# A hand-ordered attention and product-key kernel on eight cores: its order of work written anew, and the rounded upper part of the similarities made by GpSimd

## The chip, the cores and the metric

One Trainium2 chip; the kernel runs on all 8 cores, each with two of the 16 batches and no exchange between them. The metric is the device time in microseconds (us) of the slowest core.

## What is computed

For x (16, 256, 128) and a context (16, 64, 128):

```python
x = x + attention(layernorm(x), ctx, ctx)        # 16 heads of 8, softmax over 64 keys
x = x + peer(layernorm(x))                       # product-key layer, below

def peer(x):
    x_norm = x * rsqrt(mean(x * x) + EPS) * norm_w
    q = (x_norm @ wq).reshape(B, T, 8, 2, 128)
    sim = einsum('bthpd,hkpd->pbthk', q, keys)   # 8 heads, 2 sides, 32 keys each
    s1, i1 = top_k(sim[0], 16); s2, i2 = top_k(sim[1], 16)
    # the best 16 of the 16 x 16 sums s1 + s2 choose 16 of 1024 experts
    final_scores, pk = top_k(all_scores, 16)
    hidden = gelu(einsum(x_norm, expert_down[final_idx])) * relu(final_scores)
    return einsum(hidden, expert_up[final_idx])
```

## The kernel before

A core has 512 rows of x, in four tiles (t = 0 to 3) of 128 rows; tiles 0 and 1 belong to one batch, 2 and 3 to the other. Five engines run their own lists of calls, written out by hand at the end of each engine's block: TensorE at L476, ScalarE (ACT) at L612, GpSimd (POOL) at L716, VectorE (DVE) at L867, and SyncE for most transfers. Each engine takes its list strictly in order and waits on semaphores, so the lists are the schedule. Each product in PSUM has a bank by hand in PLACES; `claim` makes TensorE wait until the bank's last holder is drained, and KEEP_WARM (L77) says how many matmuls of zeros are put ahead of a product once its bank is free.

For each tile the work is this. Attention: VectorE takes mean and variance, GpSimd makes the inverse root (`inverse_root`, L652: an addition of eps, L657, and a power, L660), VectorE scales, TensorE turns and projects to q and scores (L350, L359), VectorE finds and subtracts the peaks, TensorE turns the scores, ScalarE takes the exponential, TensorE multiplies with v (`attend`, L383), VectorE divides, and `project_out` (L394) makes the projection (L398) and adds x and the bias by a second matmul (L400). Then the second layer norm, its turn (L406), and the similarities, one matmul of 512 columns (L412), of 8 heads x 2 sides x 32 keys.

Routing: ScalarE copies the similarities out of PSUM twice: `copy_sims` (L581) in fp32 to `sims`, `copy_high` (L584, L587) in fp32r, the rounded upper part, to half of `sims_hl`. GpSimd's `split` (L668) subtracts the two and writes the lower part to the other half. TensorE turns both (`turn_sims`, L414) and ScalarE copies that to `simsT`. Beside it VectorE's `sort` (L804, two halves of 4 heads a tile) takes the best 8 of each list, GpSimd's `pair_cands` (L675) makes candidate sums, and `find_best` (L823) finds the 16th best sum of each head.

Experts: for each of 4 x 8 heads TensorE spreads the similarities to all 1024 sums (`pair`, L439, two banks), ScalarE's `find_below` (L599, L603) marks those below the 16th best, TensorE adds a great negative number there (`lower`, L449), and the rest is summed over the heads into `kept`: mostly by VectorE's `add_kept` (L839, L849), 24 heads in all, and by ScalarE's `keep` (L606) for the 8 of ACT_HEADS: one each of tiles 0 and 1, and three each of 2 and 3, whose second and third go to another buffer (`kept_more`, L211) and are added by GpSimd (`add_more`, L707, L714). Then TensorE turns the sum (`turn_kept`, L458), `gate` (L857, L860) multiplies it with the gelu of `hidden` (L429), `mix` (L468) multiplies with the up matrix, and `finish` (L862) adds the residual. The pairs of banks are four slots.

ScalarE holds one table of functions at a time; the load of the table with gelu stands ahead of the first gelu in its list (L597), the first load at L538.

In the order before, tile 2 goes ahead of tile 1 and OUT_ORDER is (0, 2, 1, 3). The diff touches the lists, PLACES and KEEP_WARM, `inverse_root` and `variance`, `project_out`, `sort`, `kept_more` and `place_free` (L509).

Of the kernel before, what the change touches and what calls it, by code (L numbers as in the profile page):

```python
# [25 lines left out]
EPS = 1e-5  # L26
RH, NK, TOP = 8, 32, 16
# [21 lines left out]
ACT_HEADS = ((1,), (1,), (1, 5, 6), (1, 5, 6))  # L49
# [65 lines left out]
PLACES.update({("pairs", *at): b for at, b in {
# [3 lines left out]
    (3, 6): 2, (3, 7): 6}.items()})  # L119
PLACES.update({("kept", *at): b for at, b in {  # L120
    (0, 0): 5, (0, 1): 2, (1, 0): 5, (1, 1): 2, (2, 0): 2, (2, 1): 4, (3, 0): 5, (3, 1): 4}.items()})
PLACES.update({("out", *at): b for at, b in {
    (0,): 3, (1,): 3, (2,): 4, (3,): 2}.items()})
PLACES.update({("lowered", *name[1:]): b for name, b in list(PLACES.items()) if name[0] == "pairs"})
WARM_BANK = BANKS - 1


def xattn_peer_kernel(nc, x, for_kv_in, for_q_in, for_out_in, wqT_in, keysT_in, downT_in, up_in, spread_in, out):
    with ExitStack() as stack:
# [62 lines left out]
        xnT = sb("xnT", [P, TILES, P])  # L192

# [55 lines left out]
        xn_ready = sems("xn_ready")  # L249
        sims_ready = sems("sims_ready")  # L250
# [26 lines left out]
        def _(pe):  # L277
# [447 lines left out]
        def _(dve):  # L725
# [113 lines left out]
            def add_kept(t, h):  # L839
# [96 lines left out]
```

## Time and profile before

| what | us |
|---|---|
| time, median of 2 runs | 97.71 (97.49 to 97.93) |
| the profiled execution, its own time | 97.58 |
| its span, slowest core (core 2) | 95.8 |
| spans of the other cores | 94.5 to 95.7 |
| busy in that span: TensorE matmul | 88.3 (92%) |
| VectorE | 77.7 (81%) |
| ScalarE | 66.6 (70%) |
| GpSimd | 45.3 (47%) |

The profiled time has 1.8 us around the span. "Busy" is the time in which an instruction ran on the engine; matmuls are pipelined, and their ends are modelled.

### The profile page before, as it was taken

Reading aid. Unit: us, or ns where it says so; the run is one execution under the profiler, and the core shown is the slowest. Engines: PE = TensorE matmul, PEld = TensorE weight load, DVE = VectorE, ACT = ScalarE, POOL = GpSimd, SP = SyncE. Lnnn points to the kernel's source line nnn. Section 1 sums busy time; section 2 is a strip of 40 time slices with the busy share of each in tenths; the row PEclk is TensorE's granted clock in tenths of the full one; section 3 lists DMA queues with packets and bytes.
Section 4 is the critical chain, followed back from the end, with each engine's and each line's share of the span. In section 5 each row is a group of like instructions: output and inputs, shape, how many; then the busy total and the mean of one; then the engine's idle time right before and its main releaser. Section 6 shows DMA issues by size and latency. Waiting matters only on the chain.

```text
span 95.8 us, 1910 instructions; the slowest of 8 cores (94.5 to 95.8 us)
## 1 busy us (share of the span) xinstructions
PE 88.3 (92%) x563; PEld 60.6 (63%) x569; DVE 77.7 (81%) x298; ACT 66.6 (70%) x99; POOL 45.3 (47%) x118
## 2 busy tenths in 40 slices
PE   5978899999999899779999999999999979999990
PEld 2335586759997638557679799673444326578890
DVE  0347999848977599979999999999788987999941
ACT  5212431677916799989799999999999997872000
POOL 1248350305887003678748898799809009000000
PEclk9999999999995799999999999999999999999999
DMA  1989985000000000000000000000000000000011
GB/s 35 239 239 310 274 279 166 0 0 0 3 7 0 0 0 3 3 0 0 0 7 3 0 0 0 27 0 7 0 0 0 0 3 0 0 0 0 27 33 29
DMA packets 2026, 4.06 MB, mean 42 GB/s; under 512 B 224, under 2 KB 1376, under 8 KB 1888
## 3 DMA queue, kind: packets, MB, share of 16 engines
q1 hardware_dynamic: 1728, 3.28, 11.9%
q0 software_dynamic: 144, 0.52, 1.8%
q10 hardware_dynamic: 144, 0.13, 0.5%
q8 instruction: 5, 0.08, 0.3%
q14 instruction: 5, 0.04, 0.1%
HBM read 3.67 MB, written 0.26 MB: 41 GB/s over the span
## 4 chain that ended last, share of the span: by engine, by line
PE 53%; DVE 30%; issue 5%; ACT 5%; DMA 3%; POOL 2%; DVEq 0%; POOLq 0%
DVE probsT L849 10%; PE psum L439 9%; PE psum L449 7%; PE psum L383 7%; PE psum L468 6%; DVE cands_rest L831 5%; PE psum L369 4%; PE psum L412 3%; PE psum L458 3%; DVE sorted L810 3%; DVE best L835 3%; DMA x_in<-in_x 3%; PE psum L359 3%; PE psum L289 2%; ACT below L603 2%
## 5 line engine op out<-in xcount | busy, mean ns | idle before, releaser
L603 ACT ACTIVATE below<-psum,best 128x1024 bf16<-128x1024 f32 x32 | 34.5, 1124 | 3.1 <-PE psum L439 2.6
L849 DVE SCALAR_TENSOR_TENSOR probsT<-psum,probsT 128x1024 f32<-128x1024 f32 x24 | 28.9, 1218 | 2.7 <-PE psum L449 0.8
L439 PE MATMUL psum<-spread,simsT 128*128 128x512 f32 x64 | 24.3, 472 | 0.2 <-DVE probsT L849 0.2
L449 PE MATMUL psum<-below,below_ident 128*128 128x512 bf16 x58 | 18.1, 386 | 0.6 <-issue 0.2
L439 PEld LDWEIGHTS psum<-spread,simsT 128*128 128x128 f32 x64 | 11.4, 198 | 5.5 <-DVE probsT L849 2.1
L672 POOL TENSOR_TENSOR sims_hl<-sims,sims_hl 128x512 fp32r<-128x512 f32 x4 | 5.1, 1274 | 10.7 <-ACT sims_hl L587 6.8
L449 PEld LDWEIGHTS psum<-below,below_ident 128*128 128x128 bf16 x64 | 4.6, 101 | 7.0 <-ACT below L603 4.1
L429 PEld LDWEIGHTS psum<-xnT,downT 128*128 128x128 f32 x64 | 8.2, 192 | 0.7 <-ACT simsT L592 0.2
L429 PE MATMUL psum<-xnT,downT 128*128 128x128 f32 x64 | 8.6, 277 | 0.0
L383 PEld LDWEIGHTS psum<-v_blocks,probsT 128*128 128x128 f32 x64 | 8.1, 194 | 0.5 <-issue 0.3
L289 PE MATMUL psum<-zeros 128*128 128x512 bf16 x21 | 7.3, 394 | 0.9 <-DVE probsT L849 0.5
L468 PEld LDWEIGHTS psum<-up,geluT 128*128 128x128 f32 x64 | 7.6, 192 | 0.6 <-DVE geluT L860 0.3
L468 PE MATMUL psum<-up,geluT 128*128 128x128 f32 x64 | 7.9, 277 | 0.0
L383 PE MATMUL psum<-v_blocks,probsT 128*128 128x18 f32 x64 | 7.7, 256 | 0.0
L831 DVE MATCH_REPLACE8 cands_rest<-best,cands 128x87 f32<-128x87 f32 x32 | 7.1, 234 | 0.0
L657 POOL TENSOR_SCALAR var_eps<-mean_var 128x1 f32<-128x1 f32 x8 | 1.5, 190 | 11.8 <-DVE mean_var L736 11.6
L714 POOL TENSOR_TENSOR probsT<-probsT,wqT 128x1024 f32<-128x1024 f32 x2 | 4.8, 2376 | 4.7 <-ACT wqT L610 4.6
L810 DVE MAX8 sorted<-sims 128x8 f32<-128x32 f32 x64 | 6.6, 177 | 0.2 <-ACT sims L581 0.2
L783 DVE TENSOR_REDUCE peak<-psum 128x8 f32<-128x512 f32 x8 | 5.2, 684 | 1.9 <-PE psum L359 1.9
L714 POOL TENSOR_TENSOR probsT<-probsT,scores 128x1024 f32<-128x1024 f32 x2 | 4.8, 2381 | 2.9 <-ACT probsT L610 2.9
L562 ACT ACTIVATE probsT<-psum 128x512 f32<-128x512 f32 x8 | 4.7, 597 | 1.8 <-PE psum L369 1.8
L860 DVE TENSOR_TENSOR geluT<-psum,geluT 128x512 f32<-128x512 f32 x8 | 5.4, 680 | 0.5 <-PE psum L458 0.5
(87 smaller groups left out, 159.7 us busy)
## 6 DMA issues: line engine op xcount, KB each, us to landing
wqT<-in_wqT SPq DMA_DIRECT2D x1, 1024.0 KB, 8.7
downT<-in_downT SPq DMA_DIRECT2D x1, 512.0 KB, 9.6
up<-in_up SPq DMA_DIRECT2D x1, 512.0 KB, 10.7
spread<-in_spread POOLq DMA_DIRECT2D x1, 512.0 KB, 4.9
x_in<-in_x SPq DMA_DIRECT2D x2, 128.0 KB, 3.6
keysT<-in_keysT SPq DMA_DIRECT2D x1, 256.0 KB, 5.9
out<-y_out SPq DMA_DIRECT2D x4, 64.0 KB, 1.5
for_kv<-in_for_kv SPq DMA_DIRECT2D x1, 195.5 KB, 3.1
```

The source lines that it names most:

```text
L289: pe.matmul(bank(b), zeros[:], zeros[:].unsqueeze(1).to_broadcast([P, BANK // P, P]), start=True, stop=True)
L383: mm = pe.matmul(ps[:, c * w:(c + 1) * w], probsT[:, t, s, n * P:(n + 1) * P], v_blocks[:, t // BATCH_TILES, c, :, :].rearrange("p a d -> ...
L429: mm = pe.matmul(ps[:, n * P:(n + 1) * P], downT[:, c * P:(c + 1) * P], xnT[:, t, :], start=True, stop=True)
L439: mm = pe.matmul(ps[:, s * BANK:(s + 1) * BANK], simsT[:, t, h, :], spread[:, s * BANK:(s + 1) * BANK], start=True, stop=False, skip_group ...
L449: mm = pe.matmul(bank(b + s), below_ident[:], below[:, b // 2, s * BANK:(s + 1) * BANK], start=False, stop=True, skip_group_check=True)
L468: mm = pe.matmul(bank(PLACES["out", t])[:, 0:D], geluT[:, t, s, n * P:(n + 1) * P], up[:, HALF_CHUNKS * s + n, :], start=(s == 0 and n == ...
L603: nc.scalar.activation(below[:, p.bank // 2, :], p.ps[:], ACT.Relu, scale=-1.0, bias=best[:, t, h, TOP - 1:TOP]).then_inc(below_ready[p.ba ...
L714: nc.gpsimd.tensor_tensor(kept(t), kept(t), kept_more(t, n), ALU.add).then_inc(kept_summed[t], 1)
L810: k = step(nc.vector.max(sorted8[:, t, h, s, :], sims[:, t, h, s, :]))
L831: reached[t, h] = step(nc.vector.match_replace(cands_rest[:, h, :], best[:, t, h, 0:MAX8], cands[:, t, h, EDGE:CANDS], 0.0))
L849: ins = nc.vector.scalar_tensor_tensor(kept(t), p.ps[:], 0.0, kept(t), ALU.max, ALU.add)
L860: nc.vector.tensor_tensor(geluT[:, t, s, :], p.ps[:], geluT[:, t, s, :], ALU.mult).then_inc(p.done, 1)
```

## The change

1. All four lists, the banks, KEEP_WARM, ACT_HEADS (the same number a tile) and DVE_LAST are written anew. The tiles go in the order 0, 1, 2, 3.
2. The upper part of the similarities is a copy by GpSimd, `pool_high`, from `sims` in SBUF, for all four tiles. `copy_high` is called no more. `split` follows it in GpSimd's list, and `sort` waits for the upper part no more.
3. ScalarE's list has `switch`, a gelu of one column, ahead of the first `find_below`; `copy_y(0)` stands ahead of the three set-up activations.
4. The matmul that adds x and the bias, `add_x`, is a call of its own ahead of the projection and its wait.
5. For the first and the second norm of tile 0, eps is added by VectorE and not by GpSimd.
6. `kept_more` has buffers of its own.
7. KEEP_WARM has 22 matmuls of zeros in other places, where it had 21.

What the diff adds for RAW_TILES, HALF_SIMS and DIRECT, which are empty, is not run and not shown. The new lists stand where their engine's block has them: TensorE's begins with `warm_up()`, ScalarE's with `copy_y(0)`, GpSimd's with `inverse_root(0, 0)`, VectorE's with `norm_in(0)`; of the first two only the stretches that the prediction speaks of are shown.

```diff
-ACT_HEADS = ((1,), (1,), (1, 5, 6), (1, 5, 6))
+ACT_HEADS = ((0,), (0,), (0, 1, 5), (0, 1, 5))
-DVE_LAST = (7, 0, 0, 2)
-OUT_ORDER = (0, 2, 1, 3)
+DVE_LAST = (6, 4, 6, 6)
+OUT_ORDER = (0, 1, 2, 3)
+HIGH_ON_POOL = (0, 1, 2, 3)
+EPS_ON_DVE = ((0, 0), (1, 0))
...
 KEEP_WARM = {
+    ('attnT', 3): 1, ('hidden', 2, 0): 1, ('kept', 2, 0): 3, ('norm', 3): 1, ('pairs', 0, 1): 2, ('pairs', 1, 3): 3,
+    ('pairs', 2, 5): 1, ('pairs', 3, 6): 1, ('probs', 0, 0): 1, ('scores', 0, 0): 3, ('simsT', 1, 0): 1,
+    ('simsT', 3, 0): 1, ('v', 1): 1, ('y', 1): 2,
...
         def kept_more(t, n):
-            return scores[:, t].rearrange("p s e -> p (s e)") if n == 1 else wqT[:, 8 * (t % 2):8 * (t % 2) + 8].rearrange("p c d -> p (c d)")
+            return scores[:, t].rearrange("p s e -> p (s e)") if n % 2 else kept_even[:, t, :]
...
+            def add_x(t):
+                ps = claim("proj", t)
+                pe.wait_ge(x_biased[t], 1)
+                pe.matmul(ps[:, 0:D], ident, x_bias[:, t, :], start=True, stop=False, skip_group_check=True)
             def project_out(t):
-                ps = claim("proj", t)
+                ps = bank(PLACES["proj", t])
                 pe.wait_ge(for_out_loaded, 16)
                 was_read("attnT", t)
-                pe.matmul(ps[:, 0:D], attnT[:, t, :], woT, start=True, stop=False, skip_group_check=True)
-                pe.wait_ge(x_biased[t], 1)
-                give(pe.matmul(ps[:, 0:D], ident, x_bias[:, t, :], start=False, stop=True, skip_group_check=True),
-                     "proj", t)
+                give(pe.matmul(ps[:, 0:D], attnT[:, t, :], woT, start=False, stop=True, skip_group_check=True), "proj", t)
...
+            warm_up(); project_k(0); project_v(0); turn_y(0); project_k(1); project_q(0); score(0); turn_y(1)
...
+            turn_scores(1, 1); turn_norm(0); score(3); similarities(0); turn_scores(2, 0); attend(1, 0); attend(1, 1)
+            turn_scores(2, 1); turn_scores(3, 1); turn_scores(3, 0); attend(2, 0); turn_sims(0, 0); attend(3, 0)
+            turn_attn(1); pair(0, 3); add_x(1); project_out(1); attend(3, 1); pair(0, 0); attend(2, 1); hidden(0, 0)
+            lower(0, 0); turn_norm(1); add_x(2); lower(0, 3); turn_attn(2); similarities(1); pair(0, 2)
...
+            lower(2, 6); pair(3, 7); lower(3, 2); pair(3, 6); lower(3, 7); turn_kept(2, 0); lower(3, 6)
+            turn_kept(2, 1); mix(2, 0); turn_kept(3, 0); turn_kept(3, 1); mix(2, 1); mix(3, 0); mix(3, 1)
...
         def place_free(engine, t, n):
-            if n > 1 and t >= 2 and len(ACT_HEADS[t - 2]) > n:
-                engine.wait_ge(kept_summed[t - 2], n)
+            if n > 2:
+                engine.wait_ge(kept_summed[t], n - 2)
...
+            def switch():
+                nc.scalar.activation(gelu_set[:], norm_w, ACT.Gelu)
...
+            copy_y(0); set_up(); copy_q(0); copy_y(1); copy_y(2); copy_q(1); exps(0, 0); exps(0, 1); copy_q(2)
+            copy_attn(0); copy_y(3); copy_folded(); exps(1, 0); copy_q(3); copy_sim_w(); copy_norm(0); copy_x1(0)
+            exps(1, 1); copy_sims(0); exps(2, 0); exps(2, 1); exps(3, 1); exps(3, 0); copy_simsT(0, 0); copy_attn(1)
+            switch(); find_below(0, 0); find_below(0, 3); copy_x1(1); copy_norm(1); keep(0, 0); copy_attn(2)
...
+            find_below(1, 5); copy_simsT(3, 1); gelu(0, 1); keep(2, 5); find_below(3, 0); find_below(1, 6); keep(3, 0)
+            find_below(1, 4); find_below(3, 1); find_below(2, 3); keep(3, 1); find_below(3, 5); find_below(2, 2)
+            find_below(2, 7); keep(3, 5); find_below(2, 4); find_below(3, 3); find_below(3, 4); find_below(2, 6)
...
+            def pool_high(t):
+                pool.wait_ge(sims_ready[t], 1)
+                nc.gpsimd.tensor_copy(sims_hl[:, t, :, 0, :], sims[:, t].rearrange("p h s k -> p h (s k)")).then_inc(high_ready[t], 1)
...
+            inverse_root(0, 0); inverse_root(0, 1); inverse_root(0, 2); inverse_root(0, 3); set_up(); add_bias(0)
+            load_spread(); inverse_root(1, 0); add_bias(1); add_bias(2); pool_high(0); split(0); pair_cands(0, 0)
+            pair_cands(0, 1); inverse_root(1, 1); add_bias(3); pool_high(1); inverse_root(1, 2); split(1)
+            pair_cands(1, 0); pool_high(2); split(2); pair_cands(2, 0); pair_cands(1, 1); inverse_root(1, 3)
+            pair_cands(2, 1); pool_high(3); split(3); pair_cands(3, 0); pair_cands(3, 1); add_more(2, 1)
+            add_more(2, 2); add_more(3, 1); add_more(3, 2)
...
             def sort(t, q):
-                dve.wait_ge(high_ready[t], 1)
+                if t not in HIGH_ON_POOL:
+                    dve.wait_ge(high_ready[t], 1)
...
+            norm_in(0); scale_in(0); norm_in(1); block_k(0); norm_in(2); norm_in(3); block_k(1); scale_in(1)
+            scale_in(2); find_peak(0, 0); find_peak(0, 1); shift_scores(0, 0); block_v(0); shift_scores(0, 1)
+            scale_in(3); block_v(1); find_peak(1, 0); find_peak(1, 1); shift_scores(1, 0); shift_scores(1, 1)
+            divide(0); find_peak(2, 0); find_peak(2, 1); norm_attended(0); shift_scores(2, 1); scale_attended(0)
+            shift_scores(2, 0); find_peak(3, 1); find_peak(3, 0); shift_scores(3, 1); shift_scores(3, 0); sort(0, 0)
+            divide(1); sort(0, 1); find_best(0, 0); norm_attended(1); divide(3); divide(2); scale_attended(1)
+            find_best(0, 1); add_kept(0, 3); norm_attended(2); sort(1, 1); sort(1, 0); add_kept(0, 2)
+            scale_attended(2); add_kept(0, 1); add_kept(0, 4); find_best(1, 0); add_kept(0, 7); sort(2, 0)
+            add_kept(0, 5); sort(2, 1); add_kept(0, 6); find_best(2, 0); norm_attended(3); add_kept(1, 2)
+            scale_attended(3); find_best(1, 1); add_kept(1, 1); find_best(2, 1); sort(3, 0); sort(3, 1)
+            add_kept(1, 7); add_kept(1, 3); find_best(3, 0); gate(0, 0); add_kept(1, 5); gate(0, 1); find_best(3, 1)
+            finish(0); add_kept(1, 6); add_kept(1, 4); gate(1, 0); add_kept(2, 3); gate(1, 1); finish(1)
+            add_kept(2, 2); add_kept(2, 7); add_kept(2, 4); add_kept(3, 3); add_kept(3, 4); add_kept(2, 6)
+            add_kept(3, 2); add_kept(3, 7); gate(2, 0); add_kept(3, 6); gate(2, 1); gate(3, 0); gate(3, 1); finish(2)
+            finish(3)
```

## Rows read from the trace of the kernel before

**Rows 1.** The cores' spans and granted clocks
```profile
core 2: 95.8 us, clock 0.982
...
core 3: 94.6 us, clock 1.000
```

**Rows 2.** Chain that ended last, by engine, from the page
```profile
PE 53%; DVE 30%; issue 5%; ACT 5%; DMA 3%; POOL 2%; DVEq 0%; POOLq 0%
```

**Rows 3.** Busy by stage: length, PE, PEld, DVE, ACT, POOL, clock, DMA share, GB/s
```profile
34.00:48.40 14.40, 13.14 (x71) 8.43 (x71) 13.14 (x47) 13.28 (x23) 8.54 (x25) 1.00 0.00 1
...
48.40:67.40 19.00, 18.75 (x124) 14.38 (x126) 18.38 (x129) 18.79 (x28) 16.11 (x46) 1.00 0.02 6
...
67.40:89.56 22.16, 21.00 (x104) 11.73 (x105) 19.55 (x19) 17.81 (x18) 6.41 (x3) 1.00 0.00 0
```

**Rows 4.** The chain's first steps: start us, length us, what
```profile
5.12 0.20 POOL var_eps L657
...
5.39 0.56 POOL rstd L660
...
9.10 1.00 DVE peak L783 x2
```

**Rows 5.** ACT timeline, first similarities: start us, length us, idle before
```profile
21.54 0.60 ACT L587 ACTIVATE sims_hl<-psum 128x512 fp32r<-128x512 f32 x1 [0.72 <-PE psum L412]
...
22.04 0.59 ACT L581 ACTIVATE sims<-psum 128x512 f32<-128x512 f32 x1
```

**Rows 6.** VectorE timeline, first similarities, same columns
```profile
22.66 0.85 DVE L810 MAX8 sorted<-sims 128x8 f32<-128x32 f32 x8 [0.15 <-ACT sims L581]
...
26.99 0.50 DVE L828 MAX8 best<-cands 128x8 f32<-128x38 f32 x4 [0.69 <-POOL cands L705]
```

**Rows 7.** ACT timeline around the gelu table load
```profile
28.06 0.28 ACT L566 ACTIVATE attnT<-psum 128x128 f32<-128x128 f32 x1 [1.59 <-PE psum L392]
...
39.44 1.28 ACT L597 ACT_TABLE_LOAD   x1
...
40.74 0.60 ACT L597 ACTIVATE geluT<-psum 128x512 f32<-128x512 f32 x1
```

**Rows 8.** Clock of core 2 in one stretch, columns as in rows 3
```profile
30.00:32.00 2.00, 1.75 (x5) 1.05 (x5) 1.97 (x17) 1.11 (x1) 0.74 (x2) 0.50 0.00 0
```

**Rows 9.** Groups of instructions by line and shape
```profile
L603 ACT ACTIVATE below<-psum,best 128x1024 bf16<-128x1024 f32 x32 | 34.5, 1124 | 3.1 <-PE psum L439 2.6 <-DVE best L835 0.4
...
L849 DVE SCALAR_TENSOR_TENSOR probsT<-psum,probsT 128x1024 f32<-128x1024 f32 x24 | 28.9, 1218 | 2.7 <-PE psum L449 0.8 <-POOL probsT L714 0.5 <-DVE probsT L849 0.5
...
L672 POOL TENSOR_TENSOR sims_hl<-sims,sims_hl 128x512 fp32r<-128x512 f32 x4 | 5.1, 1274 | 10.7 <-ACT sims_hl L587 6.8 <-ACT sims L581 3.9
...
L400 PE MATMUL psum<-x_bias,for_q 128*128 128x128 f32 x8 | 1.8, 312 | 0.0
...
L644 POOL COPY v_blocks<-for_kv 128x16 f32<-128x16 f32 x2 | 0.3, 206 | 0.0
```

**Rows 10.** VectorE timeline from the first summed head to the end
```profile
34.00 3.87 DVE L849 SCALAR_TENSOR_TENSOR probsT<-psum,probsT 128x1024 f32<-128x1024 f32 x3
...
37.79 0.83 DVE L810 MAX8 sorted<-sims 128x8 f32<-128x32 f32 x8
...
39.01 2.54 DVE L849 SCALAR_TENSOR_TENSOR probsT<-psum,probsT 128x1024 f32<-128x1024 f32 x2
...
65.53 0.49 DVE L828 MAX8 best<-cands 128x8 f32<-128x38 f32 x4
...
67.41 1.21 DVE L849 SCALAR_TENSOR_TENSOR probsT<-psum,probsT 128x1024 f32<-128x1024 f32 x1
...
69.14 2.36 DVE L849 SCALAR_TENSOR_TENSOR probsT<-psum,probsT 128x1024 f32<-128x1024 f32 x2 [0.52 <-POOL probsT L714]
...
93.58 0.29 DVE L865 TENSOR_TENSOR y_out<-psum,x 128x128 f32<-128x128 f32 x1 [1.50 <-PE psum L468]
```

**Rows 11.** GpSimd timeline, first instruction behind the last candidates
```profile
64.21 2.38 POOL L714 TENSOR_TENSOR probsT<-probsT,scores 128x1024 f32<-128x1024 f32 x1
```

More of the change, by code:

```diff
@@ L26 @@
 EPS = 1e-5
+EPS_STEPS = ((1.0, EPS), (1.0 + EPS, EPS * EPS))
 RH, NK, TOP = 8, 32, 16
@@ new lines, in _ @@
+            lower(0, 7); pair(1, 0); lower(0, 5); turn_sims(1, 1); pair(0, 6); lower(1, 0); hidden(1, 0); lower(0, 6)
+            turn_sims(2, 0); turn_sims(2, 1); pair(1, 2); turn_attn(3); hidden(2, 0); pair(1, 1); add_x(3)
+            project_out(3); lower(1, 2); pair(2, 1); lower(1, 1); turn_norm(3); pair(2, 0); similarities(3)
+            lower(2, 1); lower(2, 0); hidden(3, 1); hidden(3, 0); pair(1, 7); pair(1, 3); turn_sims(3, 0); lower(1, 7)
+            pair(2, 5); lower(1, 3); pair(1, 5); turn_sims(3, 1); hidden(0, 1); turn_kept(0, 0); lower(2, 5)
@@ L612, in _ @@
             load()
-            set_up(); copy_y(0); copy_q(0); copy_y(1); copy_q(1); copy_y(2); copy_q(2); exps(0, 0); exps(0, 1)
-            copy_attn(0); copy_y(3); copy_folded(); exps(2, 0); copy_q(3); copy_sim_w(); copy_norm(0); exps(1, 1)
-            copy_x1(0); copy_high(0); copy_sims(0); exps(2, 1); exps(3, 0); exps(1, 0); copy_simsT(0, 0); exps(3, 1)
-            copy_simsT(0, 1); copy_attn(2); find_below(0, 1); find_below(0, 0); keep(0, 1); find_below(0, 4)
-            copy_norm(2); find_below(0, 2); copy_x1(2); copy_sims(2); copy_high(2); find_below(0, 6); find_below(0, 3)
@@ L618, in _ @@
-            copy_attn(1); gelu(0, 1); copy_simsT(2, 0); copy_simsT(2, 1); find_below(0, 5); find_below(0, 7)
-            copy_x1(1); copy_norm(1); gelu(2, 1); copy_attn(3); copy_sims(1); copy_high(1); find_below(2, 6)
-            gelu(1, 1); find_below(2, 5); keep(2, 6); gelu(0, 0); keep(2, 5); copy_x1(3); copy_simsT(1, 1)
-            copy_norm(3); copy_simsT(1, 0); find_below(2, 1); gelu(1, 0); copy_high(3); copy_sims(3); find_below(1, 1)
-            gelu(2, 0); keep(2, 1); copy_simsT(3, 0); copy_simsT(3, 1); find_below(1, 3); gelu(3, 1); keep(1, 1)
@@ new lines, in _ @@
+            copy_sims(2); gelu(2, 1); find_below(1, 0); copy_simsT(1, 1); find_below(0, 6); keep(1, 0)
+            copy_simsT(2, 0); copy_simsT(2, 1); copy_attn(3); gelu(1, 0); find_below(1, 2); find_below(1, 1)
+            gelu(2, 0); find_below(2, 1); copy_norm(3); copy_x1(3); find_below(2, 0); copy_sims(3); keep(2, 1)
+            keep(2, 0); gelu(3, 1); gelu(3, 0); find_below(1, 7); find_below(1, 3); copy_simsT(3, 0); find_below(2, 5)
+            find_below(1, 5); copy_simsT(3, 1); gelu(0, 1); keep(2, 5); find_below(3, 0); find_below(1, 6); keep(3, 0)
@@ L835, in find_best, with keep_direct @@
                     nc.vector.max(best[:, t, h, MAX8:TOP], cands_rest[:, h, :]).then_inc(cut_ready[q][t], 1)
+                direct = [h for h in heads if h in DIRECT[t]]
+                if direct:
+                    hs = slice(direct[0], direct[-1] + 1)
+                    dve.wait_ge(cut_ready[q][t], HALF_HEADS // 2)
+                    k = step(nc.vector.tensor_scalar(above[:, t, hs], best[:, t, hs, TOP - 1], 0.0, None, ALU.max))
+                    for h in direct:
+                        floors[t, h] = k
+            def keep_direct(t, h):
+                p = product(dve, "pairs", t, h)
+                n = ACT_HEADS[t].index(h)
+                place_free(dve, t, n)
+                dve.wait_ge(dve_step, floors[t, h])
+                nc.vector.scalar_tensor_tensor(kept_more(t, n) if n else kept(t), p.ps[:], above[:, t, h:h + 1], p.ps[:],
+                                               ALU.is_ge, ALU.mult).then_inc(p.done, 1)
+            floors = {}
             summed, added = {}, []
@@ L871, in _ @@
-            scale_attended(0); find_peak(3, 0); shift_scores(3, 0); find_peak(3, 1); sort(0, 0); shift_scores(3, 1)
-            divide(2); sort(0, 1); find_best(0, 0); divide(1); norm_attended(2); find_best(0, 1); divide(3)
-            scale_attended(2); add_kept(0, 0); add_kept(0, 4); add_kept(0, 2); sort(2, 1); add_kept(0, 6)
-            add_kept(0, 3); norm_attended(1); sort(2, 0); scale_attended(1); find_best(2, 1); add_kept(0, 5)
-            add_kept(0, 7); sort(1, 0); norm_attended(3); sort(1, 1); scale_attended(3); find_best(2, 0); gate(0, 0)
```

195 lines of the change are left out of this document (114 added, 81 removed), and 6 rows, old and new, of the table PLACES.

## The prediction, made before the changed kernel was run

> **What bounds the kernel now.** I read the cores' spans first. The slowest core shows a mean granted clock of 0.982 and 95.8 us; a core that kept 1.000 ended at 94.6 [rows 1]. The stretch at the lower level is early: 0.50 of the clock, the 1.2 GHz level, at 30 to 32 us [rows 8]. So some 1.2 us of the time before is one such stretch.
>
> Second, the chain that ended last: TensorE has 53% of it, VectorE 30%, ScalarE 5% [rows 2]. Third, the stages. In 34.0 to 48.4 us VectorE is busy 13.1 and ScalarE 13.3 of 14.4 us; in 48.4 to 67.4 TensorE, VectorE and ScalarE are all busy over 18.3 of 19.0, and GpSimd 16.1; in 67.4 to 89.56, where the last summed head ends, VectorE is busy 19.55 of 22.16 [rows 3]. No engine alone is the bound; VectorE is nearest to it from the first summed head at 34.0 on [rows 10], and so I count the change by VectorE's list: how early it starts, what is done by a given moment, and what idle time is left. Behind the last summed head stands a tail: three gates, 24 matmuls of mix, finish at 93.58 [rows 10].
>
> The sum is made against the profiled execution, 97.58 us of its own time, which is 0.13 below the median of 97.71.
>
> **The start.** Before, GpSimd served tile 1's inverse root ahead of tile 0's: tile 0's eps step is at 5.12, its power at 5.39 to 5.95, and the first peaks start at 9.10 [rows 4]. Now tile 0 is first, which takes away one such pair (0.20 and 0.56, with hops 0.9 us), and eps by VectorE swaps a 0.20 us step for one of the same order. `copy_y(0)` ahead of the set-up puts three short activations beside the q projection; three matmuls of zeros ahead of the first scores may cost 0.2. I take -1.0 us (bounds -1.2 and 0). Up to the first similarities TensorE has the same products as before, so the 1.0 should last until there.
>
> **ScalarE's upper part goes.** Before, `copy_high` of tile 0 at 21.54 stands ahead of `copy_sims` at 22.04 [rows 5], and sort starts at 22.66 [rows 6]. Without it the similarities are in SBUF at about 20.6 + 0.6 = 21.2. But VectorE now has both halves of tile 3's peaks and shifts ahead of sort: scores of tile 3 end near 19.5, four operations of 0.6, so sort(0,0) starts at about 22.0, with one shift (0.6 us) more behind it than before. On ScalarE four times 0.60 [rows 5] go, 2.4 us, and 2 of it in stages where ScalarE is full [rows 3].
>
> **GpSimd's copy comes.** No row shows such a copy. The nearest is the subtraction of the same size into the same tile, 1.274 us; the least is the copy of 16 columns, 0.206 [rows 9]. I take 1.27, the row of the same size, and keep 0.2 and 2.0 as bounds (it could contend with VectorE). For tile 0: copy 21.2 to 22.5, subtraction to 23.8, `pair_cands` as before 2.9 us, to 26.7. VectorE's find_best started at 26.99 after waiting 0.69 [rows 6]; now at 26.75. So copy and subtraction eat most of the lead, and VectorE is idle 1.5 us there, having done sort (1.22 [rows 10]) twice and a divide. The Trainium skill, "GPSIMD Engine Reference", section "When to use GPSIMD", calls one-input elementwise work there roughly line rate, and its section on performance has 769 ns for a best case of 512 elements; by that each copy would be 0.5 us shorter, find_best(0,0) would start at 26.25, and no later step of my walk would move, for GpSimd is early at each.
>
> **The gelu table.** Before, the load took 39.44 to 40.74, in ScalarE's full stage, and TensorE waited behind it [rows 7]. Now `switch` is behind `copy_attn(1)`, where ScalarE was idle: it had waited 1.59 us before 28.06 [rows 7]. In the walk the load ends near 27.8, pair(0,0) is there at 28.6, so it costs nothing; if that cover is gone it costs its 1.3 us again. The Trainium skill, "ScalarE: Activation LUTs", section "What ACT_TABLE_LOAD costs", adds a drain of about 1380 ns to the 1283 ns. The trace doesn't bear that out: load and the gelu behind it take 1.30 us from start to start [rows 7]; with the drain the load would end at 29.1, 0.5 us late for the first mark.
>
> **add_x, buffers, zeros.** `add_x` ahead takes one fp32 matmul of 0.22 to 0.31 [rows 9] off each path from projection to norm: 0.2 us for tile 1, nothing where VectorE isn't waiting. Own buffers for `kept_more` take away waits that no row shows as late: 0. One matmul of zeros more: 0.2 at most, in gaps.
>
> **VectorE's walk.** Costs: sort 1.22, find_best 1.88, a summed head 1.2, gate 0.6 [rows 10], norms with divide about 0.5. From 26.75: find_best(0,0) to 28.6; norm_attended(1), divide(3), divide(2), which waits for attend(2,1), scale_attended(1) to 30.3; find_best(0,1) to 32.15; the first summed head at 32.25, where ScalarE's keep(0,0) is just done. Before it is 34.00 [rows 10]: -1.75.
>
> By 48.3 us the old list had, since its first head, 7 heads, 2 sorts and a find_best. The new list's order, with marks at 1.0 us each on ScalarE (1.12 [rows 9], overlapping the next by 0.1) and each wait followed, gives 7 heads, 4 sorts (of tiles 1 and 2) and a find_best: two sorts, 2.4 us, ahead. The next stretch holds five find_bests, two sorts, five heads and two gates, 19.7 us, so the last find_best, (3,1), ends at 68.05, where before it ended at 67.41 [rows 10]. Then 12 heads are left where 14 were: 2 x 1.2 = 2.4 less 0.65 later, 1.75 ahead, and a fourth finish costs 0.2. GpSimd in the same walk finishes pair_cands(3,1) at 64.0, 2.2 us before VectorE asks for it.
>
> In the last stage the old list has 2.6 us of idle time [rows 3], of it 0.52 for GpSimd's add_more at 69.14 [rows 10]. In the new list keep(2,5) and keep(3,5) come well ahead of the remaining marks, the sums by GpSimd are ready at 68.7 and 76.7, and add_kept(2,3) and (3,3) ask at 71.3 and 77. ScalarE, 2 us lighter, ends its marks some 3 us sooner. I take 0.9 us of the idle time as gone; the walk itself has none, but TensorE and ScalarE were as full as VectorE before, so I don't believe that.
>
> Tail: again gates, 24 matmuls and finish, 4 us as before. Sum: -1.75 + 0.2 - 0.9 = -2.4, so 97.58 - 2.4 = **95.2 us**. The clock stretch stays in this sum.
>
> **Rivals.**
> (a) *GpSimd's queue becomes the bound.* Place: 34 to 67 us. For: it is already busy 16.1 of 19.0 us in 48.4 to 67.4 [rows 3], four copies of 1.27 are 5.1 us, pool_high(3) and split(3) stand ahead of both pair_cands of tile 3, and copy_simsT, behind split, holds up ScalarE's list. Against: in 34.0 to 48.4 it has 5.9 us idle, and my walk leaves 2.2 us. Price: if every copy falls on its path, the last cands, before just ahead of 64.21 [rows 11], come at 64.2 + 5.1 - 1.0 = 68.3; find_best(3,1) ends at 70.2, 12 heads of 1.2 against 14 still to come: 70.2 - 67.4 - 2.4 = +0.4, so 98.0; with ScalarE held up behind it as well, a second copy's time for each of the last two tiles, 100.5. It decides against the change once the copies make cands late by over 4.6 us (2.2 of slack and 2.4 of gain).
> (b) *The gain is given back in the last stage.* Its three engines are busy 21.0, 19.55 and 17.8 of 22.16 us [rows 3]; the new order could run them in turn with four slots, so that VectorE waits after each head. Then only the start stays: 97.58 - 1.0 = 96.6. Also a table load that isn't hidden comes out here.
> (c) *The clock falls for longer.* Six attends now stand close together, with only one pair among them, and core 2 fell behind just such work. Another stretch costs what the one before did, 1.2 [rows 1]: 96.4.
> (d) *No stretch at the lower clock, and the walk holds without idle time.* 95.2 - 1.2 - 0.7 = 93.3, and 94.0 with the first alone.
>
> **Chances.** Forecast 0.40; (a) 0.16, two fifths of it over 2% slower; (b) 0.19; (c) 0.12; (d) 0.13. Two per cent, about what a measurement of this kernel can tell from no change, is 95.76 and 99.66. Faster by over 2%: most of the forecast's 0.40 (0.34), all of (d), a quarter each of (b) and (c): 0.56. Slower by over 2%: 0.07 from (a), 0.05 from a long stretch of the clock behind (b): 0.12. The rest, 0.32, is within. The range leaves out the worst of (a) and the best of (d): 93.2 to 97.9.
>
> **What would show it.** In the profile after: first peaks near 8.1; ScalarE with 96 instructions for 99 and no `copy_high`, the table load near 26.5 in idle time; a GpSimd copy of 128x512, near 1.3 us; find_best(0,0) at 26.8, the first head at 32.3; VectorE idle not over 2 us between 34 and 67; the last find_best ending near 68 with 12 heads behind it; under 2 us of idle time in the last stage before the tail. The forecast is wrong if VectorE waits for cands or TensorE for simsT by microseconds (a), if the last stage shows more idle time than 2.6 (b), or if the span of a core at clock 1.000 is not below 94.6.

## The result, and the profile after

Against the kernel before, the changed kernel's time has a ratio of 0.9885 (95% interval 0.9836 to 0.9934): 1.15% faster, where 95.2 against 97.71 us, 2.6%, was forecast. The comparison leaves out executions in which one die is disturbed or which are over 1.5% above the fastest of their kernel, and here that hides something: over all 27 executions the median is 98.59 us (95.88 to 99.23), over all 26 of the kernel before 98.19, so by the medians the change is 0.4 us slower. The spread of the cores explains both.

The spans of the profiled execution, 98.97 us of its own time:

```profile
core 0: 93.7 us, clock 1.000
core 1: 93.3 us, clock 1.000
...
core 4: 95.4 us, clock 1.000
core 5: 97.2 us, clock 1.000
```

Four of its eight cores are shown. One is at 93.7 us and one at 93.3, below the 94.6 of a core at full clock before [rows 1], but core 4 has 95.4 and core 5 has 97.2, all at a mean granted clock of 1.000. It is the same in the other executions: of 28 with spans listed, 224 cores, 153 lie below 94.9 us, 36 at 94.9 to 96.3, 24 above 96.3 (to 97.3), and 11 show a lowered mean clock. The slowest of eight sets the time, so only 3 of the 28 executions have all their cores below 94.9. What the early part of TensorE looks like on cores 0, 4 and 5 (start, length, group, and the wait ahead of it; L322 and L305 are matmuls of zeros, L375 the first scores):

```profile
0.99 3.59 PE L322 MATMUL psum<-zeros 128*128 128x512 bf16 x8 [0.99 <-POOL zeros L791]
...
5.59 0.33 PE L359 MATMUL psum<-for_q,y 128*128 128x128 f32 x1
...
6.67 0.81 PE L305 MATMUL psum<-zeros 128*128 128x512 bf16 x3
7.41 0.71 PE L375 MATMUL psum<-k_blocks,qT 32*128 32x256 f32 x8
```

```profile
0.98 3.60 PE L322 MATMUL psum<-zeros 128*128 128x512 bf16 x8 [0.98 <-POOL zeros L791]
...
7.07 1.49 PE L305 MATMUL psum<-zeros 128*128 128x512 bf16 x3
8.49 1.24 PE L375 MATMUL psum<-k_blocks,qT 32*128 32x256 f32 x8
9.66 0.90 PE L305 MATMUL psum<-zeros 128*128 128x512 bf16 x2
...
10.62 0.38 PE L305 MATMUL psum<-zeros 128*128 128x512 bf16 x1
```

```profile
0.99 3.60 PE L322 MATMUL psum<-zeros 128*128 128x512 bf16 x8 [0.99 <-POOL zeros L791]
...
7.72 1.49 PE L305 MATMUL psum<-zeros 128*128 128x512 bf16 x3
9.14 1.24 PE L375 MATMUL psum<-k_blocks,qT 32*128 32x256 f32 x8
...
13.34 0.47 PE L305 MATMUL psum<-zeros 128*128 128x512 bf16 x1
```

On these three cores the eight zeros at the start are alike to 0.01 us, 3.59 or 3.60 us for eight, that is 0.45 each: the lower level, 1.2 GHz. On three others TensorE rose while they ran. Core 6:

```profile
0.99 3.24 PE L322 MATMUL psum<-zeros 128*128 128x512 bf16 x8 [0.99 <-POOL zeros L791]
```

On core 0 the next three zeros take 0.81 us together, the upper level, and the turn of y at 5.59 is at it already (0.33 us, 0.45 on core 4). On core 4 the same three take 1.49 us, and the eight products of the first scores 1.24 instead of 0.71; a single zero is back at 0.38 us only at 10.62. On core 5 one at 13.34 is still between. And yet the granted clock of these stretches reads 1.00 (core 5, columns as in rows 3):

```profile
7.00:10.00 3.00, 2.86 (x14) 1.35 (x13) 1.60 (x7) 0.88 (x5) 2.67 (x9) 1.00 0.98 292
10.00:13.00 3.00, 3.00 (x14) 1.27 (x11) 2.57 (x6) 0.49 (x2) 1.09 (x2) 1.00 0.97 324
```

So the time is lost in the first 13 us on some cores, and nothing of it shows in the mean clock. VectorE on core 0, which rose early:

```profile
8.18 1.29 DVE L877 TENSOR_REDUCE peak<-psum 128x8 f32<-128x512 f32 x2 [0.36 <-PE psum L375]
...
22.04 0.83 DVE L904 MAX8 sorted<-sims 128x8 f32<-128x32 f32 x8
...
26.29 0.50 DVE L923 MAX8 best<-cands 128x8 f32<-128x38 f32 x4 [1.38 <-POOL cands L780]
...
32.39 1.22 DVE L961 SCALAR_TENSOR_TENSOR probsT<-psum,probsT 128x1024 f32<-128x1024 f32 x1
...
67.59 2.54 DVE L961 SCALAR_TENSOR_TENSOR probsT<-psum,probsT 128x1024 f32<-128x1024 f32 x2
70.94 0.69 DVE L972 TENSOR_TENSOR geluT<-psum,geluT 128x512 f32<-128x512 f32 x1 [0.81 <-PE psum L494]
...
74.61 0.29 DVE L977 TENSOR_TENSOR y_out<-psum,x 128x128 f32<-128x128 f32 x1 [1.25 <-PE psum L504]
75.47 1.22 DVE L961 SCALAR_TENSOR_TENSOR probsT<-psum,probsT 128x1024 f32<-128x1024 f32 x1 [0.57 <-PE psum L485]
77.15 8.64 DVE L961 SCALAR_TENSOR_TENSOR probsT<-psum,probsT 128x1024 f32<-128x1024 f32 x7 [0.46 <-DVE probsT L961]
...
91.45 0.29 DVE L977 TENSOR_TENSOR y_out<-psum,x 128x128 f32<-128x128 f32 x1 [1.49 <-PE psum L504]
```

The first peaks start at 8.18 (9.10 in [rows 4]), sort of tile 0 at 22.04 (22.66 in [rows 6]), find_best at 26.29 (26.99), the first summed head at 32.39 (34.00 in [rows 10]), and behind the last find_best, which ends at 67.40, stand 12 heads, where 15 stood behind 67.41. From 70.1 to 77.15 VectorE is then idle four times: 0.81 for the turned sum of tile 1, 1.25 for its mix, 0.57 for a lowered product, and 0.46. Finish starts at 91.45 (93.58).

The rows of before are those of core 2, which had the stretch at the lower level at 28 to 34 us. Core 0 after is better held against a core of before that had none and whose x landed at the same time (3.43 us, 3.40 on core 0 after), core 4:

```profile
8.38 0.71 PE L359 MATMUL psum<-k_blocks,qT 32*128 32x256 f32 x8 [0.29 <-ACT qT L557]
...
32.65 3.87 DVE L849 SCALAR_TENSOR_TENSOR probsT<-psum,probsT 128x1024 f32<-128x1024 f32 x3
...
66.08 1.21 DVE L849 SCALAR_TENSOR_TENSOR probsT<-psum,probsT 128x1024 f32<-128x1024 f32 x1
...
92.25 0.29 DVE L865 TENSOR_TENSOR y_out<-psum,x 128x128 f32<-128x128 f32 x1 [1.50 <-PE psum L468]
```

| us | before, core 4 | after, core 0 | gain | gain forecast |
|---|---|---|---|---|
| first scores | 8.38 | 7.41 | 0.97 | 1.0 |
| first summed head | 32.65 | 32.39 | 0.26 | 1.75 |
| last find_best ends, heads behind it | 66.08, 15 | 67.40, 12 | | |
| finish | 92.25 | 91.45 | 0.8 | 2.4 |

So between cores that rose early and kept the full clock the change is worth 0.8 us. (The median span of the cores of the changed kernel below 94.9 is 93.8, that of the cores of before at full clock 94.6.)

The engines of core 0 by stage, and GpSimd's copy:

```profile
34.00:48.40 14.40, 13.87 (x84) 9.24 (x84) 14.16 (x72) 13.50 (x21) 10.12 (x29) 1.00 0.01 2
48.40:67.40 19.00, 18.37 (x111) 12.87 (x110) 18.73 (x106) 18.45 (x24) 16.27 (x44) 1.00 0.00 1
67.40:87.50 20.10, 18.30 (x95) 10.50 (x93) 16.59 (x19) 15.20 (x15) 5.68 (x3) 1.00 0.02 7
```

```profile
L747 POOL TENSOR_TENSOR sims_hl<-sims,sims_hl 128x512 fp32r<-128x512 f32 x4 | 5.1, 1280 | 0.4
...
L741 POOL CAST sims_hl<-sims 128x512 fp32r<-128x512 f32 x4 | 2.4, 612 | 8.9 <-ACT sims L636 8.9
```

VectorE is busy 14.16 of 14.40 and 18.73 of 19.00 us, against 13.14 and 18.38 [rows 3]; in the last stage the idle time is 3.5 of 20.1 (2.6 of 22.2). The copy takes 612 ns, half of the subtraction beside it. The table load now lies at 26.62 to 27.90 us, with 0.49 us of ScalarE's idle time still behind it.

### The profile page after: what moved, and what is told of

Its sections match the earlier page's. It is cut to its first block, busy times and chain, and to the rows that moved or that the text cites. A ratio compares the mean times of both kernels' runs of the same rounds, so it can differ in the third digit from the quotient of the medians.

```text
span 97.2 us, 1914 instructions; the slowest of 8 cores (93.3 to 97.2 us)
## 1 busy us (share of the span) xinstructions
PE 90.4 (93%) x570; PEld 61.4 (63%) x570; DVE 77.9 (80%) x300; ACT 65.8 (68%) x96; POOL 47.3 (49%) x120
## 3 DMA queue, kind: packets, MB, share of 16 engines
HBM read 3.67 MB, written 0.26 MB: 41 GB/s over the span
## 4 chain that ended last, share of the span: by engine, by line
DVE 39%; PE 38%; POOL 8%; issue 7%; DMA 4%; ACT 1%; SPq 0%; DVEq 0%; POOLq 0%
DVE probsT L961 21%; PE psum L504 6%; DVE cands_rest L926 5%; PE psum L305 4%; DMA for_kv<-in_for_kv 4%; PE psum L375 3%; PE psum L485 3%; PE psum L475 3%; DVE sorted L904 3%; DVE best L930 3%; PE psum L438 2%; PE psum L494 2%; PE psum L385 2%; PE psum L364 2%; DVE best L923 2%
## 5 line engine op out<-in xcount | busy, mean ns | idle before, releaser
L485 PE MATMUL psum<-below,below_ident 128*128 128x512 bf16 x64 | 18.6, 382 | 0.4 <-ACT below L673 0.3
L475 PEld LDWEIGHTS psum<-spread,simsT 128*128 128x128 f32 x64 | 10.6, 190 | 5.9 <-DVE probsT L961 3.0
L730 POOL TENSOR_TENSOR rstd<-var_eps,neg_half 128x1 f32<-128x1 f32 x8 | 4.5, 560 | 12.3 <-DVE var_eps L818 11.8
L305 PE MATMUL psum<-zeros 128*128 128x512 bf16 x22 | 8.5, 455 | 0.0
L741 POOL CAST sims_hl<-sims 128x512 fp32r<-128x512 f32 x4 | 2.4, 610 | 9.0 <-ACT sims L636 9.0
L596 ACT ACTIVATE yT<-psum 128x128 f32<-128x128 f32 x4 | 1.0, 277 | 7.6 <-PE psum L359 7.6
```

What stands on the lines that cost most here:

```text
L305: pe.matmul(bank(b), zeros[:], zeros[:].unsqueeze(1).to_broadcast([P, BANK // P, P]), start=True, stop=True)
L475: mm = pe.matmul(ps[:, s * BANK:(s + 1) * BANK], simsT[:, t, h, :], spread[:, s * BANK:(s + 1) * BANK], start=True, stop=h in DIRECT[t], s ...
L485: mm = pe.matmul(bank(b + s), below_ident[:], below[:, b // 2, s * BANK:(s + 1) * BANK], start=False, stop=True, skip_group_check=True)
```

## The experiments

The theory from these traces (A): the four matmuls of zeros that the old KEEP_WARM has ahead of the first k projection and the first turn of y, and the new one lacks, hold TensorE busy until it has risen; without them many cores stay at the lower level until 10 or 13 us. The rival (B): late transfers at the start, since x landed 0.9 us later on core 5 than on core 0.

**e1: the four zeros back.**

```diff
 KEEP_WARM = {
+    ('k', 0): 1, ('y', 0): 3,
```

> The changed kernel with four matmuls of zeros where the kernel before has them: one ahead of the first k projection, three ahead of the first turn of y. Theory A (the start: without these four, TensorE still runs at its lower level from 5 us on, in some cores until 10.4 us, in some until 13.4, and the slowest core sets the time): all spans between 93.5 and 94.6 us, the zeros cost at most 0.5 us, time 95.6 to 96.4, a ratio to the kernel before of 0.975 to 0.985, hardly any core at 95.5 or 97. Rival B (the late cores are made by late transfers, the zeros have no part in it): spans of 95.4 and 97 in as many cores as after, time 97 to 99.

97.18 us, ratio 0.9925 (0.9886 to 0.9963). The late cores are gone: the spans of the 80 cores of ten executions lie between 93.5 and 95.2, none at a lowered clock. But the zeros cost more than 0.5 us on some cores, where they run at the lower level and stand ahead of a turn of y whose input is ready (core 2):

```profile
5.88 1.34 PE L306 MATMUL psum<-zeros 128*128 128x512 bf16 x3
7.06 0.27 PE L360 MATMUL psum<-for_q,y 128*128 128x128 f32 x1
```

The three take 1.34 us and the turn starts at 7.06, where core 0 had it at 5.59 without them. The longest spans are some 0.5 us above those of e4 below; the times are 0.8 above, as in six of the ten executions the time is 2.0 to 2.8 us longer than the longest span, where it is 1.75 to 1.9 in e3 and e4. That part is not explained. A is right about the late cores and missed the price.

**e2: the kernel before without the four.**

```diff
-    ..., ('k', 0): 1, ..., ('y', 0): 3,
```

> The kernel before without those same four matmuls of zeros. Theory A: cores with spans 2 to 3.5 us above the others appear in most runs, time up by 1.5 to 3 us, ratio 1.01 to 1.03. Rival B: spans as before, ratio 0.995 to 1.005.

99.97 us, ratio 1.0163 (1.0073 to 1.0252). Its cores with a mean clock of 1.000 have spans of 95.9 to 96.9, where those of the kernel before beside it have 94.1 to 95.4; 23 of its 32 cores show a lowered clock, of the kernel before 38 of 120. Two things happen. Cores 1, 2 and 5 of the profiled execution stay at the lower level until 12 us or later, as the late cores after do until 10 or 13. The five others rise early and fall back. Core 6:

```profile
4.87 0.43 PE L330 MATMUL psum<-for_kv 128*128 128x64 f32 x2 [0.29 <-DMA for_kv<-in_for_kv]
...
6.80 0.56 PE L343 MATMUL psum<-for_q,y 128*128 128x128 f32 x2 [1.50 <-DVE y L740]
...
8.67 1.23 PE L359 MATMUL psum<-k_blocks,qT 32*128 32x256 f32 x8 [0.23 <-ACT qT L557]
```

TensorE is idle for 1.50 us where the three zeros had been, and the first scores take 1.23 us. Only this fall is on record. Core 6 at 7 to 13 us, and core 2 at 10 to 13, whose first scores take 1.23 us too:

```profile
7.00:10.00 3.00, 2.74 (x19) 1.56 (x18) 1.77 (x8) 0.81 (x3) 2.33 (x7) 0.70 0.93 279
10.00:13.00 3.00, 3.00 (x13) 1.99 (x14) 3.00 (x8) 0.90 (x3) 1.03 (x4) 0.50 0.98 320
```

```profile
10.00:13.00 3.00, 3.00 (x18) 1.58 (x11) 2.26 (x6) 0.54 (x2) 1.53 (x5) 1.00 0.92 326
```

The same four matmuls decide it in either order of the work. Late transfers alone, B, don't make a late core: x landed at 4.26 us on core 5 after, which was late, but at 4.47 on a core of e4 and at 4.82 on one of e9, which were not; and core 5 of e2 had it at 3.34 and was late. What picks the cores is open. After, the late ones were the three that had x last (3.67, 3.81 and 4.26); and up to 5 us TensorE was busy 4.01 us on core 0, which rose, and 4.02 on core 4, which did not.

**e3 and e4: other ways to hold TensorE busy.**

```diff
 KEEP_WARM = {                     # e3
+    ('k', 0): 2, ('k', 1): 1, ('q', 0): 1,
-WARM_UPS = 8                      # e4
+WARM_UPS = 10
```

> The changed kernel with four matmuls of zeros in other places of the start: two ahead of the first k projection, one ahead of the second, one ahead of the first q projection. Theory A: like the run with them in the old places, if what counts is that zeros run from 4.4 us to the first scores; spans 93.5 to 94.6, ratio 0.975 to 0.985. If the three in one block ahead of y count: late cores stay in part. Rival B: as after.

> The changed kernel with 10 instead of 8 matmuls of zeros at the very start, in one block, which ends near 5.4 us in place of 4.6. Theory A: TensorE is at its upper level when the k projections start in more cores than after, at a cost of up to 0.9 us to all: spans 94.3 to 94.8, few late ones, ratio 0.98 to 0.99. Rival B: every span 0.8 us up, late cores as after, ratio 0.995 to 1.01.

e3: 96.45 us, ratio 0.9835 (0.9789 to 0.9881), spans 93.3 to 94.6. e4: 96.34 us, 0.9829 (0.9773 to 0.9884), spans 93.6 to 94.6. Neither has one late core in 32. Core 4 of e4, on the row of zeros that took 1.49 us after:

```profile
0.99 4.45 PE L322 MATMUL psum<-zeros 128*128 128x512 bf16 x10 [0.99 <-POOL zeros L791]
5.23 0.53 PE L346 MATMUL psum<-for_kv 128*128 128x64 f32 x2
...
7.43 0.81 PE L305 MATMUL psum<-zeros 128*128 128x512 bf16 x3
8.17 0.71 PE L375 MATMUL psum<-k_blocks,qT 32*128 32x256 f32 x8
```

On core 4 the ten zeros end 0.9 us later than the eight, and all that follows starts some 0.8 us later than on core 0 of the changed kernel; but it is at the upper level when the first scores start, and so are the other seven cores (each takes 0.71 us for them). The changed kernel with two matmuls more is 1.7% faster than the kernel before.

Most of this is not a shorter way through the work. At the full clock the kernel before has a median span of 94.6 us and e4 and e9 have 94.3 and 94.1; the one execution of the kernel before, of the 29 whose cores are listed beside the experiments, in which no core shows a lowered clock took 96.80 us. The rest is that e4 and e9 have no core at a lowered clock, where the 28 other executions have one or more.

**The parts, one undone at a time, on e4 as the base.** For these there is no ratio to the kernel before, so they are held against the base, at 96.34 us in e4 and 96.41 where it was run once more, on another chip (e9). Its eight executions lie between 96.15 and 96.78. e5 to e8 ran on a third chip, without the base beside them, so differences of 0.3 us are not sure.

> The changed kernel with 10 warm-up matmuls once more, as the base beside the three others. Every theory: 96.2 to 96.5 us, spans of 93.6 to 94.6.

*e5: the upper part of the similarities back on ScalarE.*

```diff
-HIGH_ON_POOL = (0, 1, 2, 3)
+HIGH_ON_POOL = ()
-... copy_sims(t); ...             # ScalarE, each t
+... copy_sims(t); copy_high(t); ...
-... pool_high(t); ...             # GpSimd, each t
```

> From here on the base is the changed kernel with 10 warm-up matmuls, whose cores all start alike (ratio 0.983, 96.3 us). This one gives the upper part of the similarities back to ScalarE, right behind its other copy, for all four tiles. Theory (the copy by GpSimd frees 2 us of a full ScalarE stage and costs nothing, 0.61 us each on an engine that is early): ScalarE's marks of the last stage come 0.5 to 2 us later, spans up by 0.5 to 1.5 us, ratio 0.988 to 0.998. Rival (ScalarE has that room, as VectorE sets the pace up to 67 us): within 0.3 us, ratio 0.981 to 0.987.

96.88 us (96.83 to 97.28), 0.5 above the base, at the theory's lower end. GpSimd's copy is a gain in this order, but not where the theory had it: from the first sort to the last find_best VectorE takes 44.3 us (22.91 to 67.23, core 2), in e4 43.5 (22.81 to 66.30, core 4), and the last stage gives 0.3 back. With `HIGH_ON_POOL` empty `sort` waits for the upper part again, so ScalarE's relief and that wait are not told apart.

*e6: no early table load.*

```diff
-            switch(); find_below(0, 0); ...
+            find_below(0, 0); ...
```

> The base without switch, so that the table is loaded at gelu(0, 0), behind copy_attn(2). Theory: the 1.3 us fall into ScalarE's full stage, the similarities of tile 1 and the marks of tile 0 behind them come 1.3 us later; time up by 0.5 to 1.3 us, ratio 0.988 to 0.997. Rival (VectorE has a queue of work there and hides it): within 0.3 us.

97.50 us (97.45 to 97.51), 1.1 above the base: nearly the whole of the load. ScalarE:

```profile
29.48 2.12 ACT L673 ACTIVATE below<-psum,best 128x1024 bf16<-128x1024 f32 x2 [2.00 <-PE psum L475]
...
33.31 1.28 ACT L667 ACT_TABLE_LOAD   x1
34.60 0.60 ACT L667 ACTIVATE geluT<-psum 128x512 f32<-128x512 f32 x1
35.10 0.59 ACT L636 ACTIVATE sims<-psum 128x512 f32<-128x512 f32 x1
```

It waits 2.00 us ahead of the first mark at 29.48, where the load would have been free, and then loads at 33.31 with the similarities of tile 1 behind it, at 35.10; VectorE waits 0.84 us for them. This is the largest of the parts that were undone.

*e7: the addition of x behind the projection, and eps on GpSimd, as before.*

```diff
-EPS_ON_DVE = ((0, 0), (1, 0))
+EPS_ON_DVE = ()
-... add_x(t); ...                 # TensorE, each t; project_out(t) with both matmuls as before
```

> The base with the second matmul of the projection behind the first, as in the kernel before, and eps added by GpSimd for every norm. Theory: worth 0.1 us at the start (eps) and at most 0.2 at tile 1's norm, so time up by 0 to 0.3 us, ratio 0.982 to 0.987. Rival (both lie on the path to the first similarities): 0.4 to 0.6 us up, ratio 0.987 to 0.990.

96.68 us (96.67 to 96.72), 0.3 above the base, at the theory's upper end and within the base's range. The two are not told apart.

Undone, the three parts cost 1.9 us together, more than the changed kernel is ahead of the kernel before at full clock (0.8). So what they cost in the new lists is not what they gained over the old ones; what the new order costs or gains without them was not tried.

**e8: the idle time of the last stage.**

```diff
-pair(2, 7); mix(1, 1); lower(3, 5); lower(2, 2); pair(2, 4)
+pair(2, 7); lower(2, 2); mix(1, 1); lower(3, 5); pair(2, 4)      # TensorE
-gate(1, 1); finish(1); add_kept(2, 2); add_kept(2, 7)
+gate(1, 1); add_kept(2, 2); finish(1); add_kept(2, 7)            # VectorE
```

> The base with lower(2, 2) ahead of mix(1, 1) and lower(3, 5) on TensorE and add_kept(2, 2) ahead of finish(1) on VectorE. Between 70 and 78 us VectorE is idle 3.1 us, 1.25 of it for the mix of tile 1 and 0.57 for lower(2, 2). Theory (TensorE's order there makes that idle time): it falls by 1.2 us or more, time down by 0.7 to 1.2 us, ratio 0.972 to 0.977. Rival (the sum by GpSimd for tile 3, which waits for ScalarE's keep(3, 5), comes later by as much, and VectorE waits there instead): time within 0.3 us of the base, the idle time ahead of add_kept(3, 3).

The median is 96.13 us, some 0.25 below the base (three of four executions at 95.90 to 96.14; the fourth took 101.40, with one die at granted clocks of 0.88 to 0.90). VectorE:

```profile
74.75 1.22 DVE L961 SCALAR_TENSOR_TENSOR probsT<-psum,probsT 128x1024 f32<-128x1024 f32 x1 [0.73 <-PE psum L485]
75.89 0.28 DVE L977 TENSOR_TENSOR y_out<-psum,x 128x128 f32<-128x128 f32 x1
77.44 1.23 DVE L961 SCALAR_TENSOR_TENSOR probsT<-psum,probsT 128x1024 f32<-128x1024 f32 x1 [1.27 <-PE psum L485]
```

The wait of 1.25 us for the mix is gone, and 1.27 us stand ahead of the next head, for lower(2, 7): it is behind pair(2, 4), and that needs the bank that finish(1) frees. The rival had a wait taking its place, but named another one; the sum by GpSimd was in time.

**e10: zeros in the attends of the kernel before.**

```diff
 KEEP_WARM = {
+    ('attn', 1): 1, ('attn', 2): 1, ('attn', 3): 1, ('pairs', 0, 1): 1,
```

> The kernel before with one matmul of zeros more ahead of each of attend of tile 1, 2 and 3 and of pair(0, 1), so that TensorE has some 512-column products in the stretch of attends ahead of 28 us. Theory (half of the change's gain in clean runs is that the stretch at the 1.2 GHz level at 28 to 33 us is gone, and its cause is what TensorE does ahead of it): hardly any core at a mean clock of 0.982 or lower, spans 94.6 to 95.4, time 96.9 to 97.4, ratio 0.988 to 0.996. Rival (the stretch comes whatever stands ahead of it): cores at 0.982 as often as before, ratio 1.000 to 1.010, as the zeros cost up to 0.9 us.

Of its 32 cores 2 show a lowered clock; of 56 cores of the kernel before beside it 17 do, and 11 of 224 of the changed kernel. So what TensorE does in the attends bears on that stretch as well, though no trace shows where those 2 and those 11 fell. The time is 97.41 and 97.60 us at best, where the kernel before had 97.54: cores at the full clock are at 94.7 to 96.0, 0.5 above theirs before, which is the price of the zeros. Over all executions the medians are 98.61 (four) and 100.58 (seven). Inconclusive as a gain.

**e11: GpSimd's copy alone, in the kernel before.** Its edit is that of e5, turned round, in the old lists, directly ahead of each split.

> The kernel before with the upper part of the similarities made by GpSimd, directly ahead of split, and nothing else of the change. Theory (the part alone, in the old order, takes 2 us off a full ScalarE and costs 0.6 us on GpSimd four times, where it is early): faster by 0.3 to 1 us, ratio 0.990 to 0.997. Rival (the old order was made round the copy on ScalarE, and split comes later for tiles 1 and 3): ratio 0.998 to 1.008.

From 96.97 us, with no core at a lowered clock, to 100.64; an execution of the kernel before without such a core had 96.80. Cores at the full clock are at 94.6 to 95.5, where those of the kernel before are at 94.2 to 95.5. The median is 98.88, where the seven executions beside it have 100.58, and 11 of its 32 cores show a lowered clock. No gain is seen in the cores at full clock from the part alone; four executions don't bear more.

**e12: the zeros of e3 and more of the last stage.** As e8, with lower(2, 7) ahead of pair(2, 4).

> The changed kernel with zeros in the other places of the start, and the last stage's order with lower(2, 7) ahead of pair(2, 4) as well. Theory (what is idle on VectorE between 70 and 78 us can go by TensorE's order): 95.4 to 95.9 us, ratio 0.972 to 0.979. Rival (the next wait takes its place, for the sum by GpSimd or for the bank that finish(1) frees): 96.0 to 96.4.

96.16 us (96.12 to 96.32), 0.25 below the base on the same chip (e9, 96.16 to 96.78), no faster than e8, and as the rival had it. The wait for lower(2, 7) falls to 0.33 us, and the head behind it waits 1.10 us, as pair(2, 4) is now later.

```profile
76.82 1.23 DVE L962 SCALAR_TENSOR_TENSOR probsT<-psum,probsT 128x1024 f32<-128x1024 f32 x1 [0.33 <-PE psum L486]
79.15 1.23 DVE L962 SCALAR_TENSOR_TENSOR probsT<-psum,probsT 128x1024 f32<-128x1024 f32 x1 [1.10 <-PE psum L486]
```

## Why the prediction was wrong, and where it was right

The direction was right in the comparison and the size was not: 2.4 us were forecast, the comparison has 1.1, and the median over all executions, 98.59, is above that of the kernel before and outside the stated range (93.2 to 97.9).

*The first step that failed* is the one on zeros in "The start" and in "add_x, buffers, zeros". The prediction counted matmuls of zeros as a cost in gaps, 0.2 us for three and 0.2 for one more, and never asked what the four that went had done between 4.4 and 6.6 us. By e1, e3, e4 and e9 against the changed kernel, and by e2 from the other side, zeros in that place keep cores from running the first 10 to 13 us at the lower level; by what means is not shown. That is worth 1.7 to 3.5 us on such a core (95.4 and 97.2 against 93.7) and some 2 us of the median (98.59 against 96.34 and 96.41). Rival (c) had the mechanism, a lower level for longer, but at the attends and for 1.2 us.

*The second* is the term of 1.75 us for the first summed head. The walk that gives 32.25 has no stretch at the lower level in it, but the 34.00 that it is held against is of core 2, which had one: core 4 of the same execution had 32.65. So some 1.3 of the 1.75 is the stretch, which the sum says it keeps. Measured between cores at full clock the term is 0.26. The lead of 1.0 at the start was there (0.97 at the first scores, 0.69 at the first sort) and went mostly between find_best(0, 0) and the first head. That 32.39 came so near to 32.25, and the finish so near to the sum, is no proof of the sum: core 0 had no stretch, and the sum says that one stays. The same sum counts 14 heads behind the last find_best of the kernel before; its list and trace have 15, so it should have had 1.2 us more of gain, and would have been further off.

*A third miss*: the time was worked out for one core. A core at 93.7 gives 95.5 us, but the slowest of eight that all rose early is at 94.4 to 94.9 (e4, e9), so 96.2 to 96.8 is what the kernel with ten zeros at the start shows, in which no core is late.

*The start otherwise*: peaks forecast at 8.1, measured 8.18 on core 0, and the gain of 1.0 is 0.97 between like cores.

*GpSimd's copy*: 1.27 us taken, 0.612 measured (0.76 from its start to that of the subtraction, core 0). The subtraction was the wrong neighbour; it reads two inputs, the copy one. The sentence on the Trainium skill's "GPSIMD Engine Reference" was nearer, and gave find_best at 26.25; it was 26.29. The copy by GpSimd and not by ScalarE is worth 0.5 us (e5). Rival (a) is out: pair_cands(3, 1) ended at 63.5, and VectorE waited for cands only once, 1.38 us at tile 0.

*The table*: forecast as free, and it is; e6 has its price at 1.1 where 1.3 was said. The trace again has the load and the gelu behind it 1.29 us apart (33.31 and 34.60 in e6), without a further drain.

*add_x and eps*: 0.2 us forecast for `add_x`, nothing for eps by itself; both undone cost 0.3, within the base's range.

*VectorE's walk*: 22.0, 32.25 and 68.05 forecast for sort, first head and last find_best; 22.04, 32.39 and 67.40 measured on core 0; 7 heads, 4 sorts and a find_best by 48.3, and 12 heads left, as forecast. *The last stage*: 1.7 us of idle time forecast (2.6 less 0.9), 3.5 measured by the same count, 3.1 of it in the four waits above. That is the direction of rival (b), and its sign, more than 2.6, is there. Against core 4 of before, three heads fewer were left (3.6 us) at a time 1.3 us later, a lead of 2.3; 0.8 of it was left at the finish. Finish of core 0 ends at 91.74, the sum had 91.5.

*The stretch at 28 to 33 us* was said to stay, and a lowered clock went from most cores: 11 of 224 show one, of the kernel before beside the experiments 70 of 232. e10 speaks for the work ahead as the cause, and doesn't say which part of it. How much each order of the tiles is worth by itself was not tried.

## What to carry to other kernels

Before zeros or dummy matmuls are moved, ask for each what clock it held up and until when, and look at it on every core: here two more at the start turned a change without a gain in the median into 1.7%. Hold a walk without disturbance against a core without one: the slowest core of a profile may owe its place to a stretch at the lower level. A forecast for eight cores is one for the slowest: give the chance that at least one is late. Where an order was planned for one engine's idle time, the next wait stands close behind: two reorderings of the last stage moved 1.2 us of it and gained 0.3 at most.

## What the runs showed of the hardware that was not expected

TensorE starts at its lower level, and when it rises differs between cores whose first eight zeros start within 0.01 us of each other: while they run on core 6 (3.24 us for the eight), by 5.6 us on core 0, between 9.66 and 10.62 on core 4, after 13 on core 5. The Trainium skill, "TensorE: Matmul & The Clock Gate", Part 1, says that the array starts throttled and that activity releases it; the trace agrees with the start, 0.45 us for each of the eight zeros on five of the eight cores.

The granted clock read 1.00 in all these stretches, in which groups of the same products took 1.24 and 0.71 us. The same page warns that such records can be unreliable on trn2; here the mean clock of 1.000 did not tell a core of 93.7 us from one of 97.2, and the durations of like matmuls did. In e2 cores of one execution show both: the five that had risen and fell back have it on record (core 6, 0.50 at 10 to 13 us), the three that had not risen yet read 1.00 (core 2, in the same stretch).

A copy with a change of type by GpSimd, 128x512 fp32 to fp32r, took 0.61 us, the same as ScalarE's copy from PSUM (0.60 [rows 5]), while a subtraction of that size took 1.28. From the start of the copy to that of the subtraction behind it passed 0.76 us.
